# Attention and mixture-of-experts layer on eight cores: attention logits made for two slots at a time in the halves of two PSUM banks

## The chip, the cores and the metric

One Trainium2 chip, all 8 cores. Each core computes 4 of the 32 sequences and the cores exchange nothing. The time is the device time of the slowest core in microseconds (us); lower is better.

## The reference, cut to what matters

```python
# x: (32, 256, 128); 16 heads of 8; clip distance R = 64
x = x + attention(layernorm(x))
x = x + ffn(layernorm(x))

# attention
dist = clip(idx[None, :] - idx[:, None], -R, R) + R
score = einsum('bhqd,bhkd->bhqk', q, k) + einsum('bhqd,qkd->bhqk', q, rel_emb_k[dist])
attn = softmax(score, axis=-1)
ctx = einsum('bhqk,bhkd->bhqd', attn, v) + einsum('bhqk,qkd->bhqd', attn, rel_emb_v[dist])
out = ctx @ W_out + b_out

# ffn: 8 experts, the top 2 by a gate, all 8 are computed and weighted
output = sum_n weights[n] * ((silu(x @ w0[n]) * (x @ w1[n])) @ wo[n])
```

Everything is float32.

## The kernel before

**Slots.** The work of attention on a core is cut into 64 slots: 4 sequences (b) x 2 halves of the heads (a unit, u) x 8 blocks of 32 queries (n, `UH` = 8). A slot makes a logits tile of 128 rows (32 queries x 4 heads) by 256 keys for each of two groups of heads (`g2` = 0, 1). Every engine has its own program, a loop over the slots, written out by hand; semaphores alone join them. Within a slot each engine takes its jobs in the fixed order given here.

**TensorE, slot s** (loop at the end of the tensor program): (1) `scores(s)`: two full products q x k (L513), one for each g2, then 8 small relative products of 64 rows by 32 columns (L522; every float32 product stands as two entries in the trace, and they are 72 to 192 keys wide by the block n). The two g2 lie in the two banks of a pair. The pair is `s_b` for all slots from 28 on; before that the odd slots use the pair `h_b`, so that two slots' logits can be alive. (2) `context(hu)` in every fourth slot (9, 13, 17, ...; always odd): probabilities times values, products of 32 columns (L571, L574, L577), in the right half of the bank `rt_b`. (3) `chain(2s)`: jobs between, which lead from one sequence to the next (transpose of x, projection, stacks and spreads of q and k, output projection, gate). They all use one bank `lx_b`, and `lx_free` waits until the one before has been read out. Their place is a half slot (hs = 2s or 2s + 1), kept in tables (`STACK`, `SPREAD`, `CX`, ...). (4) from slot 28 (`FFN_SLOT`) on, one half of an expert: in even slots `hidden(j, 0)`, in odd slots `hidden(j, 1)` (6 products each, L598 to L600) and then `output` of the expert before (8 products, L612). (5) `band_transposes(s - 5)` (L547, `LB` = 5). (6) `chain(2s + 1)`. (7) `transposes(s - LT)`, 4 transposes of the probabilities (L534), with `LT` = 1.

**What these wait for.** `scores(s)` waits until the logits that were last in its banks have gone through the exponential. `context(hu)` in slot 4hu + 9 waits among others for the read-out `rT` of `band_transposes(4hu + 3)`, which TensorE issued in the slot just before. `hidden(j, 1)` waits for `gated(j - 1)` on VectorE, since both use the bank `h_b[1]`; `output(j)` waits for `gated(j)`.

**VectorE, slot s**: `max_of(s)` (L961, one reduce over both g2, it needs `scores(s)`), `take_context` before slot 28, `chain(2s)` (among others `take_spread` L905 and `residual` L980 to L987), then from slot 28 in even slots `gated` (L1042) and `add_expert` (L1053), in odd slots `silu` (L1036), then before slot 28 `take_rT` (L1061), and `chain(2s + 1)`.

**ScalarE, slot s**: in odd slots from 28 on `tanh` (L839), then `softmax(s)` (L808, two exponentials, they need `max_of(s)`), `take_context` from slot 28 (L832), `chain(2s)`, `take_rT` from slot 28 (L824), `chain(2s + 1)`, `take_pT(s - LT)` (L816, it needs the transposes).

**The queue of SyncE (SP)**: the band of relative values is cut out by a way through DRAM. In slot s the queue issues `store_p(s)` (L299: one DMA, it needs both exponentials of slot s), and in even slots then `load_prel` of the two slots before (L309: four DMAs; they wait until the two stores of these slots have landed). `band_transposes` of the even block waits for these four. The waits stand in the queue in order: what is behind them waits too.

**GpSimd**: `build_a2`, `mask_far(s - LT)` and the splitting of the weights; it has the least to do.

After slot 63 the rest of the experts follows, two halves of an expert a slot in the end.

```python
def logits(slot):
    return HP if slot < FFN_SLOT and slot % 2 else SP_
...
for slot in range(SLOTS + 1):
    if slot < UH * NU:
        store_p(slot)
    t = slot - 1
    if 0 <= t < UH * NU and t % 2 == 1:
        load_prel(t // UH, t % UH - 1)
```

Of the kernel before, what the change touches and what calls it, by code (L numbers as in the profile page):

```python
# [44 lines left out]
LT, LB = 1, 5  # L46
# [42 lines left out]
def layer_program(nc, x, w_qkv, small, sel_in, ek_win, pick_in, w0, w1, wo, out):  # L89
    ctx = ExitStack()  # L90
    with ctx:
# [48 lines left out]
        nmax = sb("nmax", [P, 2, NG])  # L140
# [39 lines left out]
        def logits(slot):  # L180
            return HP if slot < FFN_SLOT and slot % 2 else SP_

        def before_on_logits(slot):
            return next((i for i in range(slot - 1, -1, -1) if logits(i) is logits(slot)), None)
# [84 lines left out]
        def _(sp):  # L269
# [163 lines left out]
        def _(pe):  # L433
# [3 lines left out]
            lx_taken = []  # L437

            def lx_free():
                for taken, count in lx_taken:  # L440
                    pe.wait_ge(taken, count)
                lx_taken.clear()

            def rows_T(b):
                lx_free()
                pe.wait_ge(s_xn, b * 2 + 2)
                for c in range(NC):
                    last = tr(LX[:, P * c:P * c + P], xn[:, c, :], ident)
                last.then_inc(s_xnT_ps, 1)
                lx_taken.append((s_xnT, b + 1))  # L450

            def project(b, o=LX):
# [4 lines left out]
                if o is LX:  # L457
                    lx_taken.append((s_qk32, b * 2 + 2))

            def stack(b, g, o=LX):  # L460
# [8 lines left out]
                if o is LX:  # L469
                    lx_taken.append((s_stk[g], b + 1))  # L470

            def spread(u, k, o=LX):
# [11 lines left out]
                if o is LX:  # L484
                    lx_taken.append((s_a1, 2 * u + k + 1))

            def values(b):
                for c in range(NC):
                    last = mm(LX[:, D * c:D * c + D], xnT[:, P * c:P * c + P], wqkv_sb[:, 2 * D:3 * D],
                              start=True, stop=True)  # L490
                last.then_inc(s_v_ps, 1)
                lx_taken.append((s_v, b + 1))

            def scores(slot):
                u, n = divmod(slot, UH)
                b, half = divmod(u, UB)
                o = logits(slot)
# [12 lines left out]
                if before_on_logits(slot) is not None:  # L510
                    pe.wait_ge(s_exp, NG * (before_on_logits(slot) + 1))
                for g2 in range(NG):
                    mm(o[:, g2, 0:S], a2[:, u % 2, g2, QS * n:QS * n + QS, :].rearrange("p q h -> p (q h)"),  # L513
                       qk[:, b % 2, 2 * half + g2, 1, :], start=True, stop=True)
                c = n // HU
                for i in range(4):
                    oct_ = 4 * n + i
                    k0, j0, width = (0, 120 - 8 * oct_, 8 * oct_ + R + 8) if c == 0 else \
                        (8 * oct_ - R, 0, S + R - 8 * oct_)
                    for g2 in range(NG):  # L520
                        rows = slice(R * g2, R * g2 + R)
                        last = mm(o[32 * i:32 * i + 32, g2, k0:k0 + width],  # L522
                                  a1[rows, u % 2, oct_, :, :].rearrange("p q h -> p (q h)"),
                                  ek[rows, c, j0:j0 + width], start=False, stop=True, skip_group_check=True)
                last.then_inc(s_s, 1)

            def transposes(t):
                v, n = divmod(t, UH)
                pe.wait_ge(s_exp, NG * (t + 1))
# [51 lines left out]
            def hidden(j, i):  # L581
# [12 lines left out]
                else:  # L594
                    pe.wait_ge(s_exp, NG * FFN_SLOT)
# [27 lines left out]
            rows_T(0)  # L623
# [9 lines left out]
            def st_pre(hs):  # L633
                if hs in ROWS_T:
                    rows_T(ROWS_T[hs])
                if hs in PROJECT:
                    lx_free()
                    project(PROJECT[hs])
                if hs in STACK:
                    lx_free()  # L640
                    stack(*STACK[hs])
                if hs in VALUES:
                    lx_free()
                    values(VALUES[hs])
                if hs in SPREAD:
                    lx_free()
                    spread(*SPREAD[hs])
                if hs == FAR_T:
                    lx_free()
                    pe.wait_ge(s_small, 16)  # L650
                    for c in range(NC):
                        last = tr(LX[:, P * c:P * c + P], edge[:, 1 - c, :], ident)
                    last.then_inc(s_far_ps, 1)
                    lx_taken.append((s_farT, 1))
                if hs == FAR_P:
                    lx_free()
                    pe.wait_ge(s_farT, 1)
                    for c in range(NC):
                        last = mm(LX[:, P * c:P * c + P], farT[:, c, :], wout_sb, start=True, stop=True)
                    last.then_inc(s_bo_ps, 1)  # L660
                    lx_taken.append((s_bout, 1))

            def st_post(hs):
                if hs in CX:
                    b, c = CX[hs]
                    lx_free()
                    pe.wait_ge(s_cT, b * 4 + 3 + c)
                    for g in range(4):
                        last = tr(LX[:, P * g:P * g + P], cT[:, g, P * c:P * c + P], ident)
                    last.then_inc(s_cx_ps, 1)  # L670
                    lx_taken.append((s_cn, b * 2 + c + 1))
                if hs in CN_T:
                    b = CN_T[hs]
                    lx_free()
                    pe.wait_ge(s_cn, b * 2 + 2)
                    for c in range(NC):
                        last = tr(LX[:, P * c:P * c + P], cn[:, c, :], ident)
# [518 lines left out]
```

## Time and profile before

| what | us |
|---|---|
| median of 3 runs | 272.92 |
| lowest, highest | 272.11, 275.52 |
| the profiled execution: its time | 272.51 |
| the profiled execution: span from first to last instruction, slowest core (core 2) | 270.7 |
| spans of the 8 cores in it | 268.0 to 270.7 |

In that execution TensorE is busy for 247.8 us of the span (92%), VectorE for 176.2, ScalarE for 142.3, GpSimd for 89.0. Times in the rows below are from the span's start on core 2. Slot 0 begins at 17.9 us, slot 28 (the first with an expert's work) at 94.99, slot 63 at 217.3; what follows is the tail. A matmul's shown duration is longer than the distance to the next one, as they overlap; the chain of waits shows distances.

### The profile page before, as it was taken

The numbers are of one execution on the slowest core, as the hardware profiler recorded it, in microseconds if no ns is written. First come the engines' busy times: TensorE is split into PE (matmuls) and PEld (weight loads), VectorE is DVE, ScalarE is ACT, GpSimd is POOL, SyncE is SP. The second block draws the span as 40 slices with busy tenths as digits, with TensorE's granted clock in tenths as the row PEclk, the third lists the DMA queues.
The fourth block names the chain that finished last, engine by engine and source line by source line (L and its number), as shares of the span: only waits on it lengthen the run. The fifth ranks groups of instructions, "written<-read, shape, count | busy, mean of one in ns | idle before, by whom it ended". The sixth has DMA issues, their size and how long they took to land.

```text
span 270.7 us, 8901 instructions; the slowest of 8 cores (268.0 to 270.7 us)
## 1 busy us (share of the span) xinstructions
PE 247.8 (92%) x3470; PEld 209.1 (77%) x3470; DVE 176.2 (65%) x422; ACT 142.3 (53%) x321; POOL 89.0 (33%) x159
## 2 busy tenths in 40 slices
PE   6759979998898898999999999999999999888993
PEld 2337657786677687888998898888988889877993
DVE  4977754575576679447674686365657555379883
ACT  1135654746456475756575757575757572322220
POOL 4506999698022344702123154311111210010000
PEclk9765888999999999999999999999999999999999
DMA  6993543543455454434353444444444442000000
GB/s 120 268 281 107 114 102 74 116 118 71 101 107 118 87 105 80 75 71 91 63 91 59 88 91 96 75 90 90 73 76 88 92 92 41 2 0 4 19 2 19
DMA packets 42473, 23.40 MB, mean 86 GB/s; under 512 B 8512, under 2 KB 41664, under 8 KB 42432
## 3 DMA queue, kind: packets, MB, share of 16 engines
q1 hardware_dynamic: 42432, 22.84, 39.8%
q8 instruction: 28, 0.46, 0.8%
q14 instruction: 13, 0.11, 0.3%
HBM read 13.19 MB, written 9.63 MB: 84 GB/s over the span
## 4 chain that ended last, share of the span: by engine, by line
PE 68%; DMA 11%; DVE 10%; SPq 4%; issue 4%; ACT 2%; DVEq 0%; ACTq 0%
PE o_b L612 11%; PE pt_b L534 7%; PE s_b L522 6%; DMA pscr<-prob 6%; PE h_b L598 5%; PE rt_b L571 5%; PE s_b L513 4%; DMA prel<-pscr 4%; PE h_b L600 4%; PE h_b L599 4%; PE rt_b L547 4%; SPq L309 4%; PE rt_b L574 2%; DVE nmax L961 2%; PE lx_b L465 2%
## 5 line engine op out<-in xcount | busy, mean ns | idle before, releaser
L961 DVE TENSOR_REDUCE nmax<-s_b 128x2 f32<-128x512 f32 x50 | 34.5, 689 | 41.7 <-PE s_b L522 41.6
L808 ACT ACTIVATE prob<-s_b,nmax 128x256 f32<-128x256 f32 x100 | 42.0, 471 | 35.5 <-DVE nmax L961 35.5
L375 POOL TENSOR_TENSOR pm<-pT,tri 128x256 f32<-128x256 f32 x32 | 23.4, 732 | 91.6 <-ACT pT L816 89.7
L816 ACT ACTIVATE pT<-pt_b 128x512 f32<-128x512 f32 x64 | 38.3, 599 | 12.6 <-PE pt_b L534 11.2
L534 PE MATMUL pt_b<-small_sb,prob 128*128 128x128 f32 x256 | 39.8, 280 | 0.0
L612 PE MATMUL o_b<-wo_sb,ffn 128*128 128x128 f32 x256 | 34.2, 276 | 3.5 <-DVE resid L1053 3.4
L361 POOL TENSOR_TENSOR a<-qk,head 128x256 fp32r<-128x256 f32 x56 | 32.6, 614 | 10.1 <-ACT qk L748 10.1
L612 PEld LDWEIGHTS o_b<-wo_sb,ffn 128*128 128x128 f32 x256 | 31.2, 191 | 4.5 <-DVE ffn L1042 3.7
L598 PE MATMUL h_b<-xw_hi,w_hi 128*128 128x256 f32 x100 | 31.8, 318 | 0.0
L534 PEld LDWEIGHTS pt_b<-small_sb,prob 128*128 128x128 f32 x256 | 31.1, 146 | 0.4 <-issue 0.2
L547 PE MATMUL rt_b<-small_sb,prel 128*128 128x128 f32 x128 | 25.2, 279 | 4.2 <-DMA prel<-pscr 3.5
L824 ACT ACTIVATE rT<-rt_b 128x256 f32<-128x256 f32 x41 | 15.7, 384 | 25.2 <-PE rt_b L547 25.2
L513 PE MATMUL s_b<-qk,a 128*128 128x256 f32 x100 | 24.8, 330 | 3.8 <-DVE qk L955 3.4
L600 PE MATMUL h_b<-xw_hi,w_lo 128*128 128x256 f32 x100 | 28.2, 282 | 0.0
L599 PE MATMUL h_b<-xw_lo,w_hi 128*128 128x256 f32 x100 | 28.0, 280 | 0.0
L522 PE MATMUL s_b<-ek,a 64*32 64x72 f32 (+15 forms) x800 | 23.3, 291 | 0.0
L571 PE MATMUL rt_b<-pT,val 128*32 128x128 f32 x512 | 20.4, 275 | 1.8 <-issue 1.0
L839 ACT ACTIVATE ffn<-h_b 128x512 f32<-128x512 f32 x25 | 15.0, 601 | 11.2 <-PE h_b L600 11.2
L547 PEld LDWEIGHTS rt_b<-small_sb,prel 128*128 128x128 f32 x128 | 15.4, 142 | 6.7 <-issue 5.6
L598 PEld LDWEIGHTS h_b<-xw_hi,w_hi 128*128 128x128 f32 x100 | 18.8, 188 | 2.2 <-issue 0.7
L1036 DVE SCALAR_TENSOR_TENSOR ffn<-ffn,h_b 128x512 f32<-128x512 f32 x25 | 17.0, 681 | 5.2 <-ACT ffn L839 5.2
L1053 DVE SCALAR_TENSOR_TENSOR resid<-o_b,wf,resid 128x128 f32<-128x128 f32 x64 | 19.3, 343 | 1.3 <-PE o_b L612 1.3
(157 smaller groups left out, 489.6 us busy)
## 6 DMA issues: line engine op xcount, KB each, us to landing
prel<-pscr SPq DMA_DIRECT2D x128, 64.0 KB, 2.9
pscr<-prob SPq DMA_DIRECT2D x32, 160.0 KB, 3.0
pscr<-prob SPq DMA_DIRECT2D x16, 128.0 KB, 3.1
pscr<-prob SPq DMA_DIRECT2D x16, 96.0 KB, 3.1
prob<-w SPq DMA_DIRECT2D x1, 1024.0 KB, 11.1
ffn<-w SPq DMA_DIRECT2D x1, 1024.0 KB, 13.5
resid<-x SPq DMA_DIRECT2D x4, 128.0 KB, 5.9
out<-resid SPq DMA_DIRECT2D x4, 128.0 KB, 2.5
```

The costliest lines, as they stand in the source:

```text
L513: mm(o[:, g2, 0:S], a2[:, u % 2, g2, QS * n:QS * n + QS, :].rearrange("p q h -> p (q h)"), qk[:, b % 2, 2 * half + g2, 1, :], start=True, ...
L522: last = mm(o[32 * i:32 * i + 32, g2, k0:k0 + width], a1[rows, u % 2, oct_, :, :].rearrange("p q h -> p (q h)"), ek[rows, c, j0:j0 + width ...
L534: last = tr(PT[:, S * g2 + P * kc:S * g2 + P * kc + P], prob[:, v % 2, n, g2, P * kc:P * kc + P], ident)
L547: last = tr(RT[:, P * g2:P * g2 + P], prel[:, n, g2, :], ident)
L571: mm(o_of(g2, m), val[:, b % 2, kc, UH * half + GH * g2 + m, :], pT[:, k, :, g2, kc, m, :], start=(kc == 0), stop=False)
L598: mm(o_m, w01_hi[:, i, e, cols], xw_hi[:, b % 2, :], start=True, stop=False)
L599: mm(o_m, w01_hi[:, i, e, cols], xw_lo[:, b % 2, :], start=False, stop=False)
L600: last = mm(o_m, w01_lo[:, i, e, cols], xw_hi[:, b % 2, :], start=False, stop=True)
L612: last = mm(OB[:, D * c:D * c + D], act_of[j % RING][:, S * m + P * c:S * m + P * c + P], wo_sb[:, e, m, :], start=(m == 0), stop=(m == NM ...
L808: f(prob[:, u % 2, n, g2, :], logits(slot)[:, g2, 0:S], ACT.Exp, bias=nmax[:, slot % 2, g2:g2 + 1], scale=1.0).then_inc(s_exp, 1)
L816: f(pT[:, hu % 2, hp, :, :, :, :].rearrange("p x c h q -> p (x c) h q"), PT[:, :].rearrange("p (a q h) -> p a h q", a=NG * NC, h=GH), ACT. ...
L961: V.tensor_reduce(nmax[:, slot % 2, :], logits(slot)[:, :, 0:S], AX.X, ALU.max, negate=True).then_inc(s_mx, 1)
```

## The change

Logits of slots s and s + 1 (s even) are made together in slot s. Each bank of the pair `s_b` holds one g2, the left half slot s, the right half slot s + 1. First come the four full products, then the 16 relative ones in one run. The pair `h_b` is no longer used for logits.

- `scores(s)`, s even, waits for all four exponentials of the pair before (`s_exp >= NG * slot`).
- VectorE: `max_of(s, 0)` at the head of slot s (both slots of g2 = 0), then `chain(2s)`, then `max_of(s, 1)`, then the rest of slot s as before. Nothing of it in odd slots.
- ScalarE: `softmax(s, 0)` in slot s behind `chain(2s)`, `softmax(s, 1)` in slot s + 1 behind `tanh` and `take_context` and ahead of `chain`. Two exponentials each, of the same size as before.
- SP: both stores in odd slots, then at once the four loads of the same two slots.
- `LT` = 2: the transposes of the probabilities, their read-out and `mask_far` come a slot later.
- Before slot 28 the jobs between use `lx_b` at even half slots and `h_b[1]` at odd ones; each bank has its own list of waits. From half slot 57 on they all use `lx_b`.

```diff
-LT, LB = 1, 5
+LT, LB = 2, 5
...
-        def logits(slot):
-            return HP if slot < FFN_SLOT and slot % 2 else SP_
+        def on_lx(hs):
+            return hs % 2 == 0 or hs > 2 * FFN_SLOT
+
+        def chain_bank(hs):
+            return LX if on_lx(hs) else HP[:, 1, :]
...
             def store_p(s):
                 u, n = divmod(s, UH)
-                sp.wait_ge(s_exp, NG * (s + 1))
+                sp.wait_ge(s_exp, NG * (s - s % 2 + 2))
...
             for slot in range(SLOTS + 1):
-                if slot < UH * NU:
+                if slot < UH * NU and slot % 2:
+                    store_p(slot - 1)
                     store_p(slot)
-                t = slot - 1
-                if 0 <= t < UH * NU and t % 2 == 1:
-                    load_prel(t // UH, t % UH - 1)
+                    load_prel(slot // UH, slot % UH - 1)
...
             def scores(slot):
...
-                if before_on_logits(slot) is not None:
-                    pe.wait_ge(s_exp, NG * (before_on_logits(slot) + 1))
-                for g2 in range(NG):
-                    mm(o[:, g2, 0:S], a2[:, u % 2, g2, QS * n:QS * n + QS, :].rearrange("p q h -> p (q h)"),
-                       qk[:, b % 2, 2 * half + g2, 1, :], start=True, stop=True)
+                if slot > 0:
+                    pe.wait_ge(s_exp, NG * slot)
+                for i in range(2):
+                    for g2 in range(NG):
+                        mm(SP_[:, g2, S * i:S * i + S],
+                           a2[:, u % 2, g2, QS * (n + i):QS * (n + i) + QS, :].rearrange("p q h -> p (q h)"),
+                           qk[:, b % 2, 2 * half + g2, 1, :], start=(i == 0), stop=True, skip_group_check=True)
                 c = n // HU
-                for i in range(4):
-                    oct_ = 4 * n + i
+                for k in range(2):
+                    for i in range(4):
+                        oct_ = 4 * (n + k) + i
...
-                last.then_inc(s_s, 1)
+                last.then_inc(s_s, 2)
...
             for slot in range(SLOTS):
-                if slot < UH * NU:
+                if slot < UH * NU and slot % 2 == 0:
                     scores(slot)
...
-                if slot < UH * NU:
-                    softmax(slot)
                 hu, rest = divmod(slot - LB - HU, HU)
                 if rest == 0 and 0 <= hu < NU * NC and slot >= FFN_SLOT:
                     take_context(hu)
+                if slot < UH * NU and slot % 2 == 1:
+                    softmax(slot - 1, 1)
                 chain(2 * slot)
+                if slot < UH * NU and slot % 2 == 0:
+                    softmax(slot, 0)
                 if FFN_SLOT <= slot < UH * NU + LB:
                     take_rT(slot - LB)
...
-            def max_of(slot):
-                dve.wait_ge(s_s, slot + 1)
-                if slot >= 2:
-                    dve.wait_ge(s_exp, NG * (slot - 1))
-                V.tensor_reduce(nmax[:, slot % 2, :], logits(slot)[:, :, 0:S], AX.X, ALU.max,
-                                negate=True).then_inc(s_mx, 1)
+            def max_of(slot, g2):
+
+                dve.wait_ge(s_s, slot + 2)
+                if slot >= 4:
+                    dve.wait_ge(s_exp, NG * (slot - 2))
+                V.tensor_reduce(nmax[:, slot // 2 % 2, g2, :], SP_[:, g2, :].rearrange("p (i k) -> p i k", i=2), AX.X,
+                                ALU.max, negate=True).then_inc(s_mx, 1)
...
             for slot in range(SLOTS):
-                if slot < UH * NU:
-                    max_of(slot)
+                if slot < UH * NU and slot % 2 == 0:
+                    max_of(slot, 0)
...
                 chain(2 * slot)
+                if slot < UH * NU and slot % 2 == 0:
+                    max_of(slot, 1)
                 for h in HALVES.get(slot, []):
```

## Rows read from the trace of the kernel before

**Rows 1.** Busy time by stretch on core 2: span, then each engine with its instructions
```profile
120.00:150.00 30.00, 29.96 (x455) 26.14 (x454) 19.37 (x43) 19.22 (x45) 6.18 (x10) 1.00 0.41 80
...
240.00:270.00 30.00, 24.54 (x202) 23.70 (x202) 23.41 (x65) 6.18 (x12) 0.82 (x2) 1.00 0.04 10
```

**Rows 2.** The chain that ended last, by line, from 50 to 100 us
```profile
by line: DMA pscr<-prob 25.3%; DMA prel<-pscr 16.1%; SPq L309 15.8%; issue 6.0%; PE s_b L522 4.6%; DVE nmax L961 4.5%; PE pt_b L534 4.5%; ACT prob L808 3.0%; PE rt_b L547 2.9%; PE s_b L513 2.5%; PE rt_b L571 2.2%; PE lx_b L465 1.7%; PE lx_b
```

**Rows 3.** SP's queue in order of time: start, time until the group's last issue ended
```profile
41.33 0.94 SPq L299 DMA_DIRECT2D pscr<-prob  x2
...
49.98 1.87 SPq L309 DMA_DIRECT2D prel<-pscr  x4
...
55.53 1.74 SPq L309 DMA_DIRECT2D prel<-pscr  x4
...
60.30 4.72 SPq L309 DMA_DIRECT2D prel<-pscr  x4
...
88.26 1.75 SPq L309 DMA_DIRECT2D prel<-pscr  x4
```

**Rows 4.** DMA issues by line: count, size each, median us from issue to landing
```profile
pscr<-prob SPq DMA_DIRECT2D x32, 160.0 KB, 3.0
```

**Rows 5.** The chain in order of time, TensorE: start, distance to the next piece
```profile
94.99 0.24 PE s_b L513 x2
...
106.28 0.29 PE s_b L522 x8
...
113.08 0.57 PE rt_b L571 x16
...
113.98 0.44 PE rt_b L571 x16
...
114.75 0.37 PE lx_b L448 x2
...
120.24 0.49 PE s_b L522 x16
...
124.74 0.32 PE lx_b L481
...
125.41 0.12 PE h_b L598
...
130.57 0.89 PE o_b L612 x8
131.47 0.22 PE rt_b L547 x2
131.69 0.44 PE pt_b L534 x4
```

**Rows 6.** One line's instructions, all slots on s_b: duration min/median/max, first and last start
```profile
L513 PE MATMUL s_b<-qk,a x100: 278/362/562, 17.9 to 217.5; 128*128 128x256 f32 x100
```

**Rows 7.** Timeline around the context of slot 25: start, duration, idle before in brackets
```profile
84.53 0.38 PE L547 MATMUL rt_b<-small_sb,prel 128*128 128x128 f32 x2
...
84.73 0.42 DVE L980 TENSOR_TENSOR resid<-lx_b,resid 128x256 f32<-128x256 f32 x1
...
85.87 0.39 DVE L1061 COPY rT<-rt_b 128x256 f32<-128x256 f32 x1
...
86.47 0.64 PE L571 MATMUL rt_b<-pT,val 128*32 128x128 f32 x16 [0.51 <-ACT pT L816]
```

**Rows 8.** Costliest groups on the page: busy us, mean ns, idle before and its releaser
```profile
L961 DVE TENSOR_REDUCE nmax<-s_b 128x2 f32<-128x512 f32 x50 | 34.5, 689 | 41.7 <-PE s_b L522 41.6
L808 ACT ACTIVATE prob<-s_b,nmax 128x256 f32<-128x256 f32 x100 | 42.0, 471 | 35.5 <-DVE nmax L961 35.5
...
L816 ACT ACTIVATE pT<-pt_b 128x512 f32<-128x512 f32 x64 | 38.3, 599 | 12.6 <-PE pt_b L534 11.2
```

**Rows 9.** Single lines of VectorE: duration min/median/max in ns, first and last start
```profile
L1042 DVE TENSOR_TENSOR ffn<-ffn,h_b x25: 654/677/699, 105.7 to 262.9; 128x512 f32<-128x512 f32 x25
...
L905 DVE TENSOR_TENSOR a<-lx_b,oct x14: 1056/1100/1132, 30.9 to 186.0; 128x512 f32<-128x512 f32 x14
```

More of the change, by code:

```diff
@@ L434, in _, with take, bank_free, rows_T @@
             mm, tr = nc.tensor.matmul, nc.tensor.transpose
[L437 to L445, printed above, removed]
+            taken_of = {False: [], True: []}
+            def take(hs, done, count):
+                taken_of[on_lx(hs)].append((done, count))
+            def bank_free(hs):
+                waits = taken_of[on_lx(hs)]
+                for done, count in waits:
+                    pe.wait_ge(done, count)
+                waits.clear()
+                return chain_bank(hs)
+            def rows_T(b, o):
                 pe.wait_ge(s_xn, b * 2 + 2)
                 for c in range(NC):
-                    last = tr(LX[:, P * c:P * c + P], xn[:, c, :], ident)
+                    last = tr(o[:, P * c:P * c + P], xn[:, c, :], ident)
                 last.then_inc(s_xnT_ps, 1)
-                lx_taken.append((s_xnT, b + 1))
-            def project(b, o=LX):
+            def project(b, o):
                 pe.wait_ge(s_xnT, b + 1)
@@ L456, in project, with stack @@
                 last.then_inc(s_qk_ps, 1)
-                if o is LX:
-                    lx_taken.append((s_qk32, b * 2 + 2))
-            def stack(b, g, o=LX):
+            def stack(b, g, o):
                 pe.wait_ge(s_hi, b + 1)
@@ new lines, in scores @@
+                for k in range(2):
+                    for i in range(4):
+                        oct_ = 4 * (n + k) + i
+                        k0, j0, width = (0, 120 - 8 * oct_, 8 * oct_ + R + 8) if c == 0 else \
+                            (8 * oct_ - R, 0, S + R - 8 * oct_)
+                        for g2 in range(NG):
+                            rows = slice(R * g2, R * g2 + R)
+                            last = mm(SP_[32 * i:32 * i + 32, g2, S * k + k0:S * k + k0 + width],
+                                      a1[rows, u % 2, oct_, :, :].rearrange("p q h -> p (q h)"),
+                                      ek[rows, c, j0:j0 + width], start=False, stop=True, skip_group_check=True)
@@ L594, in hidden @@
                 else:
-                    pe.wait_ge(s_exp, NG * FFN_SLOT)
+                    for done, count in taken_of[False]:
+                        pe.wait_ge(done, count)
                 for m in range(NM):
@@ L622, in _ @@
             pe.wait_ge(s_id, 16)
-            rows_T(0)
+            rows_T(0, LX)
+            take(0, s_xnT, 1)
             pe.wait_ge(s_wqkv, 16)
@@ L680, in st_post @@
                 if hs in OUT_PROJ:
                     b = OUT_PROJ[hs]
-                    lx_free()
+                    o = bank_free(hs)
                     pe.wait_ge(s_cnT, b + 1)
                     for c in range(NC):
-                        last = mm(LX[:, P * c:P * c + P], cnT[:, P * c:P * c + P], wout_sb, start=True, stop=True)
+                        last = mm(o[:, P * c:P * c + P], cnT[:, P * c:P * c + P], wout_sb, start=True, stop=True)
                     last.then_inc(s_op_ps, 1)
-                    lx_taken.append((s_x1, b + 1))
+                    take(hs, s_x1, b + 1)
@@ L696, in st_post @@
                 if hs in GATE:
                     b = GATE[hs]
-                    lx_free()
+                    o = bank_free(hs)
                     pe.wait_ge(s_xs, b + 1)
                     for c in range(NC):
-                        last = mm(LX[:, NE * c:NE * c + NE], xs[:, P * c:P * c + P], gate_sb, start=True, stop=True)
+                        last = mm(o[:, NE * c:NE * c + NE], xs[:, P * c:P * c + P], gate_sb, start=True, stop=True)
                     last.then_inc(s_g_ps, 1)
-                    lx_taken.append((s_lg, b + 1))
+                    take(hs, s_lg, b + 1)
@@ L795, in chain, with softmax @@
                 st_post(hs)
-            def softmax(slot):
+            def softmax(slot, g2):
                 u, n = divmod(slot, UH)
-                act.wait_ge(s_mx, slot + 1)
-                if u >= 2:
-                    act.wait_ge(s_pt_ps, UH * (u - 2) + n + 1)
+                act.wait_ge(s_mx, slot + g2 + 1)
+                if u >= 2 and g2 == 0:
+                    act.wait_ge(s_pt_ps, UH * (u - 2) + n + 2)
                     act.wait_ge(s_pw[n // 2], (u - 1) * 32)
-                if slot == UH:
+                if slot == UH and g2 == 0:
                     act.wait_ge(s_part, 2 * NE)
@@ L806, in softmax @@
                     act.wait_ge(s_selr, NG + 1)
-                for g2 in range(NG):
-                    f(prob[:, u % 2, n, g2, :], logits(slot)[:, g2, 0:S], ACT.Exp,
-                      bias=nmax[:, slot % 2, g2:g2 + 1], scale=1.0).then_inc(s_exp, 1)
+                for i in range(2):
+                    f(prob[:, u % 2, n + i, g2, :], SP_[:, g2, S * i:S * i + S], ACT.Exp,
+                      bias=nmax[:, slot // 2 % 2, g2, i:i + 1], scale=1.0).then_inc(s_exp, 1)
             def take_pT(t):
```

130 lines of the change are left out of this document (59 added, 71 removed).

## The prediction

> **What bounds the kernel now.** I first split the span at the slots. Slot 28 starts at 94.99 us [rows 5], slot 0 at 17.9 and slot 63 at about 217.3 [rows 6]. So slots 0 to 28 take 77.1 us, 2.75 a slot or 5.5 a pair, and slots 28 to 63 take 122.3 us for 35, 3.5 a slot or 7.0 a pair.
>
> From slot 28 on TensorE is the bound: it is busy for 29.96 of 30 us between 120 and 150 [rows 1]. What it issues costs time there, and what others do costs nothing as long as it comes in time.
>
> Before slot 28 it is another thing. The chain of waits from 50 to 100 us stands for 57% on the way through DRAM: the stores 25.3%, the loads 16.1%, the issue of the loads 15.8% [rows 2]. The queue of SP shows why: four loads take 1.74 to 1.87 us to issue, once 4.72, the next store can be issued only then, and the next four loads wait until it has landed, 3.0 us [rows 3, 4]. That is 1.75 + 0.1 + 3.0 = 4.85 us a pair at the least; from 49.98 to 88.26 there are seven periods, 5.47 each [rows 3]. TensorE's own work is little below that, so both matter.
>
> The tail from 218 us on has no logits (24.54 of 30 us busy [rows 1]); the change leaves its order alone. I count it at nothing.
>
> **What goes away on TensorE.** (a) A run of 8 relative products takes 0.29 to 0.49 us by its width, with what follows kept out till the last is through [rows 5]. From block to block the run grows with the width of its last product, 72 to 192 keys: 120 keys more are 0.20 us more, so 0.12 us of the 0.29 is width and 0.17 is a cost of each run. One run of 16 saves it once: 0.17 a pair. (b) The first full product behind such a run takes 0.32 in place of 0.12 (rows 5, L481 against L598): 0.20, saved once in pairs where no context follows. Where a context follows, it is itself of 32 columns and takes 0.57 in place of 0.44 [rows 5]; after the change it comes behind full products, and I assume that it pays the same. From slot 28 on there are 18 pairs, 9 with a context in their odd slot: 18 x 0.17 + 9 x 0.20 = 4.9 us. Were (a) nothing, 1.8 would be left; were the context's entry free too, 6.1.
>
> The Trainium skill, TensorEngine Tiling (Array Packing), section Key Properties, says that a change of tiling mode drains the array. By it both the context's entry and its exit stay, as assumed; the 0.32 against 0.12 agrees [rows 5].
>
> **What comes in its place: slots are no longer alike.** The even slot now holds both logits: 4 x 0.12 + about 0.60 = 1.08 us. Then hidden 6 x 0.12 plus 0.20 = 0.92, band 0.22, transposes 0.44 [rows 5]: 2.67 us without jobs between. The odd slot has 0.72 + 0.89 + 0.22 + 0.44 = 2.27, with a context 1.67 more (113.08 to 114.75 [rows 5]). I walk through one pair from its start at 0, with 0.15 us from the last product's start to the reader, and each reduce 0.69, exponential pair 0.84, rT 0.39, pT 0.60, gated 0.68, spread 1.1 [rows 7 to 9].
>
> (c) VectorE: reduce g2 = 0 from 1.24 to 1.93, reduce g2 = 1 to 2.64, gated to 3.34. TensorE wants to issue hidden(j, 1), which needs that gated, at 2.67: it waits for 0.75. Before, the one reduce in the even slot was through by 1.5 and gated by 2.2, against an odd slot that began with 0.65 of logits after 3.3: no wait. Behind hidden(j, 1) stand output, band and transposes, all of it. A context (1.67) in front hides this wait, so only the other 9 pairs pay. Jobs between lengthen both sides. Where VectorE has the spread in front of the second reduce (slots 30, 46) gated ends at 4.4 and TensorE comes at 3.6: 0.9 each. Slots 38 and 54 (context rows against two small jobs): 0.4 each; 42 and 58: 0.45 each, the exponentials of the pair included; 50: 0.8; 62: 0.7; 34 has the projection in front and pays nothing. Sum 5.0 us.
>
> (d) The context in odd slots needs rT of the band transposes issued just before. So far the logits (0.65) lay between and hid the copy. Even so slot 25 shows the wait: band at 84.53, VectorE held by the residual and its sums until 85.87, rT to 86.26, context at 86.47 with 0.51 idle [rows 7] (the row names pT, which was read out earlier; rT is what ended last). Now only the transposes (0.44) lie between. ScalarE has rT behind the chain job and the exponentials of g2 = 0, which end at 1.93 + 0.03 + 0.84 = 2.80, so rT is there at 3.2 and the context would start at 2.67: 0.5. With a stack's read-out (0.6) ahead of the exponentials 0.7, with a spread or output projection in TensorE's own slot 0.2. Four pairs at 0.7, four at 0.2, one at 0.6: 4.2 us over the 9 pairs.
>
> (e) All four exponentials must be through at the next pair's start. The last two start on ScalarE behind pT (3.8) and tanh (4.4) and end at 5.25; a bare pair without context lasts 4.94, but none of the pairs is bare once (c) has delayed it. Nothing beyond (c).
>
> Slots 28 to 63: -4.9 + 5.0 + 4.2 = +4.3 us. Bounds: each wait falls away where an engine comes 0.5 us sooner than in my walk, and then -6.1 is left; if all 9 of each kind wait for 0.9, it is 16.2 - 1.8 = +14.
>
> **Slots 0 to 27.** SP: the second store was issued under the shadow of the first one's landing. Now the loads wait for both, and it is issued first: two stores take 0.94, so the second is 0.47 later [rows 3]. The least period becomes 0.47 + 3.0 + 0.1 + 1.75 = 5.3; with the excess of today (5.47 - 4.85 = 0.6) it is 5.9. For it speaks that no store is in flight when loads are issued, which may take the excess away. The engines' loop is as near: logits live in one pair of banks, so a pair can't start before the four exponentials. VectorE has rT too, behind both reduces: context pairs come to 5.5 to 7.5 us (the wait of (d) is 0.7 to 1.8 here), the others to 4.3 to 4.9, about 5.6 in the mean. I take 5.65 against 5.47, over 12 pairs +2.2 us. Bounds 5.3 and 6.1: -2 and +7.5.
>
> The second bank for the jobs between: nearly all of TensorE's jobs stand at even half slots (only the values at odd ones), so it parts almost nothing. Zero, and at most the few tenths of us that values now wait. The transposes a slot later: they have to be there four slots on at the earliest need. Zero; if not, (d) grows. GpSimd's mask moves with them and is idle for most of the time.
>
> The Trainium skill, DMA: Bandwidth & Descriptors, under Where the ~2 us actually goes, says that most of the fixed cost of a small DMA is the receipt of its last write. By that the landing would stay near its value when two stores are in flight together, as I assume; the median of 3.0 us [rows 4] holds both cases.
>
> **Sum.** 4.3 + 2.2 = +6.5 us on the profiled execution's 272.5 (span 270.7 and 1.8 around it; the median of the runs is 272.9, 0.4 above): 279.0 us, 2.2% above the median. That leaves the first pairs out, which start one behind the other; their cost is inside the bounds of slots 0 to 27.
>
> **Rivals.** (A) The waits of (c) and (d) come out at about half, since TensorE, once late, finds the next one ready: -4.9 + 4.6, and SP as today: 272.5 to 275, say 273.5. For it: both waits were worked out from a synchronous start, and busy VectorE (19.4 of 30 us) and ScalarE (19.2) leave room [rows 1]. Against: both stand in the fixed order of the programs, and slot 25 shows one already. (B) The other side: faster. The reduce and exponentials of a pair come in one block, the stores find them ready, and the loads never queue behind a store in flight: period 5.3 before slot 28, -2; and beyond it gated comes ahead of its hidden, so -4.9 stays whole: 265.6. It decides where gated's end, 3.34 in the walk, falls below 2.67. Against it: two reduces and gated are 2.06 us by themselves and can't start before 1.2. (C) SP's queue becomes the whole bound of the first part at 6.0 us a pair and more: +6.4 there, 283. For it: 4.72 us for one set of loads [rows 3]. Against: the excess had stores in flight.
>
> That the change doesn't do what it says isn't a case: both slots' logits come out of one step in the code.
>
> **Chances.** The forecast 0.38; (A) 0.36; (B) 0.12; (C) 0.14. A measurement of this kernel can tell about 2% from no change, that is 5.5 us. Faster by over 2%: 0.12. Within 2%: 0.43, (A) and the lower edge of the forecast. Slower: 0.45, the rest. The forecast's own range is 275 to 283. The range reaches into (A) and (C), with the edge of (B) left out: 269 to 285.
>
> **What would show it.** After: runs of 32 relative entries (16 products) with one 0.32 behind them; TensorE idle or stretched before L598 in h_b[1] in odd slots released by gated (L1042), and before the context (L571) by rT; fewer than 29.9 of 30 us busy in the middle; loads of SP 5.6 us apart before slot 28; slot 28 at about 97 and the last logits (slot 62) at about 221. Wrong if TensorE stays at 29.9 of 30 there (then (c) and (d) fail), or if slot 28 comes before 95.

## The result and the profile after

The changed kernel takes 280.5 us, the median of 4 runs (lowest 279.86), against 273.25 for the kernel before on the same chip: ratio 1.0256, 95% interval 1.0195 to 1.0317. So it is slower; that it is slower by more than 2% is likely, not certain, as the interval reaches just below. Forecast were 279.0, slower, in a range of 269 to 285. One of the 4 runs took 299.03 us with the cores of one die at a lower granted clock; the ratios leave such runs out, and for x_rt, whose profiled execution was of this kind, the parts below are medians of the other die's four cores. The profiled execution has a span of 278.5 us on its slowest core, core 6. What follows cuts the span at the starts of the logits of slots 0, 28 and 62, as the median over the eight cores of each profiled execution:

| us | slots 0 to 28 | slots 28 to 62 | slot 62 to the end |
|---|---|---|---|
| before | 76.3 | 120.0 | 56.0 |
| after | 81.7 | 120.6 | 56.8 |
| difference | +5.4 | +0.6 | +0.8 |
| forecast | +2.2 | +4.3 for slot 28 to the end | |

The sign and the sum hold, but the loss sits in another part than forecast. Of the signs named ahead, slot 28 was forecast at about 97 us and slot 62 at about 221; on core 6 they start at 101.0 and 221.7, in the median over the cores at 98.2 and 218.9.

**Middle.** Busy time by stretch, after (span, then TensorE, its weight loads, VectorE, ScalarE, GpSimd, granted clock), the answer to [rows 1]:

```profile
120.00:150.00 30.00, 29.22 (x466) 26.57 (x456) 18.34 (x41) 18.90 (x45) 5.89 (x10) 1.00 0.43 82
```

TensorE was busy for 29.96 of 30 us; now 0.7 us more are missing. Who waited for whom from 97 to 225 us: engine and line waited, for whom, us in total, times, longest (PE is TensorE's products, PEld its weight loads).

```profile
PEld rt_b L572 <- issue: 4.7, 9, 0.8
...
PEld h_b L600 <- DVE ffn L1052: 3.1, 5, 0.8
PE rt_b L572 <- issue: 2.8, 9, 0.6
...
PE h_b L600 <- DVE ffn L1052: 1.9, 5, 0.5
```

The two waits of the forecast are there by name: all 9 contexts wait (2.8 us), and hidden(j, 1) waits for gated (L1052) 5 times (1.9 us). From slot 28 to 62 TensorE's idle time is 4.6 to 4.8 us on every core, against 1.0 to 1.1 before. The chain of waits, after, shows both (start, distance to the next piece):

```profile
104.66 0.37 issue
105.03 0.65 PE rt_b L572 x16
...
106.00 0.44 PE rt_b L572 x16
...
111.48 0.67 DVE nmax L971
112.16 0.60 DVE ffn L1052
112.76 0.04 issue
112.81 0.39 PE h_b L600
...
115.81 0.55 PE s_b L523 x28
...
117.02 0.32 PE h_b L600
...
123.71 0.76 PE s_b L523 x32
```

The first four answer to the walk of (d) and the next to (c). In slot 30 the second reduce runs from 111.48, gated behind it, and only then hidden at 112.81. What "issue" hides at 104.66 is told by the timeline of the same stretch (start, duration, idle before):

```profile
103.84 0.38 PE L548 MATMUL rt_b<-small_sb,prel 128*128 128x128 f32 x2
...
104.43 0.39 ACT L831 ACTIVATE rT<-rt_b 128x256 f32<-128x256 f32 x1
...
105.03 0.65 PE L572 MATMUL rt_b<-pT,val 128*32 128x128 f32 x16 [0.37 <-issue]
```

rT ends at 104.82 (104.43 + 0.39) and the context starts 0.2 us later. In [rows 7] the same wait came from a residual on VectorE; here rT stands behind ScalarE's exponentials, which run from 103.72 to 104.55 (the shown times of two jobs on one engine overlap a little). The chain's runs of relative products answer to [rows 5]: 0.55 for blocks 0 and 1, where the two runs before took 0.33 and 0.38, and 0.76 for blocks 2 and 3 (0.43 and 0.49).

**The first part.** SP's queue, after (core 6), the answer to [rows 3]:

```profile
50.48 1.77 SPq L311 DMA_DIRECT2D prel<-pscr  x4
52.34 0.89 SPq L301 DMA_DIRECT2D pscr<-prob  x2
56.26 1.88 SPq L311 DMA_DIRECT2D prel<-pscr  x4
58.24 0.90 SPq L301 DMA_DIRECT2D pscr<-prob  x2
62.02 3.05 SPq L311 DMA_DIRECT2D prel<-pscr  x4
...
95.00 1.75 SPq L311 DMA_DIRECT2D prel<-pscr  x4
```

Both stores follow the loads at once and the next loads come 3.8 to 3.9 us after the first store starts. From 50.48 to 95.00 there are seven periods, 6.4 us each, against 5.47 on core 2 before; core 6 is the longest of the eight, and in the median over the cores the same seven take 6.0 each against 5.5. The median over all stores in the kernel is shorter than before, 2.4 in place of 3.0 us from issue to landing [rows 4]:

```profile
pscr<-prob SPq DMA_DIRECT2D x32, 160.0 KB, 2.4
```

So the stores land sooner in the whole, and the period still grows. The chain of waits of the same part shows the engines' loop next to it (after, core 6):

```profile
58.20 0.63 PE s_b L523 x13
...
59.46 0.09 DVE a L914
...
60.37 0.67 DVE nmax L971
61.04 0.34 DVE rT L1071
61.38 0.04 issue
61.43 0.44 PE rt_b L548 x2
...
64.79 0.41 issue
65.20 0.64 PE rt_b L572 x16
```

The relative products end, VectorE does the first reduce, the spread, the second reduce and rT in this order, and only then TensorE goes on with the next band transposes. On core 6 the queue and this loop stand in turn on the path. Core 5 of the same execution has neither a DMA nor an issue of SP in its chain from slot 0 to 28, and it still takes 78.9 us there, more than any core before (74.5 to 78.3).

Where the loop waits is told by TensorE's idle time in front of the contexts and of the full products of the logits (from the page of the kernel before, then of the changed one: busy us, mean ns, idle before):

```profile
L571 PE MATMUL rt_b<-pT,val 128*32 128x128 f32 x512 | 20.4, 275 | 1.8 <-issue 1.0
```

```profile
L572 PE MATMUL rt_b<-pT,val 128*32 128x128 f32 x512 | 20.7, 275 | 9.2 <-ACT pT L823 4.6
L512 PE MATMUL s_b<-qk,a 128*128 128x256 f32 x128 | 24.7, 318 | 3.6 <-DVE qk L964 3.4
```

Before slot 28 the five contexts (slots 9 to 25) make TensorE idle for 0.9 to 1.1 us in sum on the cores of the kernel before, and for 5.6 to 5.8 on all cores of the changed one: 4.6 of the 5.4 us. The wait of logits for the exponentials of the pair before, which is what one pair of banks could cost directly, is 0.2 us (3.4 of the 3.6 are for q and k ahead of the first slot). And the idle time in front of the band transposes that wait for loads did not grow: 2.3 to 5.2 us by core before, 0 to 4.5 after. Here is the context of slot 25 after (core 6), to be laid beside [rows 7]:

```profile
90.31 0.38 PE L548 MATMUL rt_b<-small_sb,prel 128*128 128x128 f32 x2
...
91.66 0.66 DVE L971 TENSOR_REDUCE nmax<-s_b 128x2 f32<-128x512 f32 x1
...
92.23 0.41 DVE L1071 COPY rT<-rt_b 128x256 f32<-128x256 f32 x1
...
92.86 0.64 PE L572 MATMUL rt_b<-pT,val 128*32 128x128 f32 x16 [1.73 <-ACT pT L823]
```

VectorE has the residual and its sums, then the second reduce, and only then rT, which ends at 92.64; the context starts 0.2 us later, as it does in all five (the row names pT again, which ended 0.7 us earlier). The idle time is 1.73 us where it was 0.51. What the queue costs and what this order costs was then tried.

### The profile page after: what moved, and what is told of

The parts are those of the page before. It is cut to its first block, busy times and chain, and to the rows that moved or that the text cites. A ratio compares the mean times of both kernels' runs of the same rounds, so it can differ in the third digit from the quotient of the medians.

```text
span 278.5 us, 8875 instructions; the slowest of 8 cores (273.8 to 278.5 us)
## 1 busy us (share of the span) xinstructions
PE 243.4 (87%) x3470; PEld 210.2 (75%) x3470; DVE 172.9 (62%) x422; ACT 140.7 (51%) x321; POOL 89.1 (32%) x159
## 4 chain that ended last, share of the span: by engine, by line
PE 69%; DVE 11%; issue 8%; DMA 5%; ACT 4%; SPq 2%; DVEq 0%; ACTq 0%
PE o_b L614 10%; PE s_b L523 8%; PE pt_b L535 8%; PE s_b L512 6%; PE rt_b L572 6%; PE h_b L600 5%; PE rt_b L548 4%; PE h_b L602 4%; PE h_b L601 3%; DMA pscr<-prob 3%; DVE nmax L971 2%; PE rt_b L575 2%; DVE ffn L1052 2%; PE lx_b L467 2%; ACT prob L815 2%
## 5 line engine op out<-in xcount | busy, mean ns | idle before, releaser
L971 DVE TENSOR_REDUCE nmax<-s_b 128x2 f32<-128x512 f32 x64 | 42.7, 683 | 54.9 <-PE s_b L523 54.9
L815 ACT ACTIVATE prob<-s_b,nmax 128x256 f32<-128x256 f32 x128 | 53.6, 476 | 29.7 <-DVE nmax L971 29.7
L535 PEld LDWEIGHTS pt_b<-small_sb,prob 128*128 128x128 f32 x256 | 30.3, 144 | 1.6 <-ACT prob L815 0.9
L523 PE MATMUL s_b<-ek,a 64*32 64x104 f32 (+15 forms) x1024 | 24.6, 299 | 0.0
L572 PEld LDWEIGHTS rt_b<-pT,val 128*32 128x32 f32 x512 | 13.4, 109 | 12.5 <-issue 12.5
L512 PEld LDWEIGHTS s_b<-qk,a 128*128 128x128 f32 x128 | 18.5, 203 | 4.8 <-issue 3.8
```

Source lines behind the costliest of these rows:

```text
L512: mm(SP_[:, g2, S * i:S * i + S], a2[:, u % 2, g2, QS * (n + i):QS * (n + i) + QS, :].rearrange("p q h -> p (q h)"), qk[:, b % 2, 2 * half ...
L523: last = mm(SP_[32 * i:32 * i + 32, g2, S * k + k0:S * k + k0 + width], a1[rows, u % 2, oct_, :, :].rearrange("p q h -> p (q h)"), ek[rows ...
L535: last = tr(PT[:, S * g2 + P * kc:S * g2 + P * kc + P], prob[:, v % 2, n, g2, P * kc:P * kc + P], ident)
L572: mm(o_of(g2, m), val[:, b % 2, kc, UH * half + GH * g2 + m, :], pT[:, k, :, g2, kc, m, :], start=(kc == 0), stop=False)
L815: f(prob[:, u % 2, n + i, g2, :], SP_[:, g2, S * i:S * i + S], ACT.Exp, bias=nmax[:, slot // 2 % 2, g2, i:i + 1], scale=1.0).then_inc(s_ex ...
L971: V.tensor_reduce(nmax[:, slot // 2 % 2, g2, :], SP_[:, g2, :].rearrange("p (i k) -> p i k", i=2), AX.X, ALU.max, negate=True).then_inc(s_ ...
```

## The experiments

All edits are against the changed kernel unless said. The parts are medians over the cores as above. Q stands for the theory that SP's queue made the first part slow, E for the one that the engines' loop did.

### x_spb: only the order of SP's queue, in the kernel before

```diff
-                sp.wait_ge(s_exp, NG * (s + 1))
+                sp.wait_ge(s_exp, NG * (s - s % 2 + 2))
...
-                if slot < UH * NU:
-                    store_p(slot)
-                t = slot - 1
-                if 0 <= t < UH * NU and t % 2 == 1:
-                    load_prel(t // UH, t % UH - 1)
+                if slot < UH * NU and slot % 2:
+                    store_p(slot - 1)
+                    store_p(slot)
+                    load_prel(slot // UH, slot % UH - 1)
```

> The kernel before with only the order of SP's queue changed: both stores in odd slots, once all four exponentials of the two slots are through, then the four loads. Compute is untouched. Theory Q (the slots before 28 got slower through SP's queue, since the second store no longer goes out under the landing of the first): loads 5.9 to 6.4 us apart before slot 28 in place of 5.47, slot 28 at 99 to 101 us in place of 95, time 276 to 279. Rival E (the engines' loop over one pair of banks made them slower): loads stay at 5.5, slot 28 at 95 to 96, time 272 to 274.

Ratio to before 1.0114 (1.0081 to 1.0146), 277.1 us. Slots 0 to 28 take 78.0 us (+1.7), the others 120.0 and 56.0 as before. So the order of SP's queue alone costs 3.1 us of the time, which is the slowest core's, and 1.7 in the median over the cores: the time lies in the window of Q, slot 28 (97.8 us on the slowest core) between the two windows. It is part of the loss, not all of it. The single cores lie from 73.9 to 81.6 us, so the median is uncertain, and they follow the clock: the four from 73.9 to 77.3 us were granted 0.93 to 1.00 of it from 17 to 92 us, the four from 78.7 to 81.6 us 0.86 to 0.91.

### z_fb and z_fa: loads that don't wait for the stores, in both kernels

```diff
-            return bass.AP(pscr.tensor, n * NG * P * PW + h * PW + 1, ...
+            return bass.AP(w0.tensor, n % 6 * NG * P * PW + h * PW + 1, ...
...
-                sp.wait_ge(s_pw[n // 2], v * 32 + 32)
-                if v == 0:
-                    sp.wait_ge(s_pmargin, 16 * 4)
-                else:
+                if v > 0:
```

The stores stay, and the loads still stand behind them in SP's queue; what goes is the wait for the landing. The relative part of the values is computed from other data of the same size.

> The kernel before, the loads of the band read from a weight tensor of the input in place of the scratch tensor, so that they need not wait for the stores (the relative part of the values is therefore wrong data, same sizes and counts). Theory Q (the stores' landing in SP's series bounds the slots before 28): slot 28 at 89 to 92 us in place of 95, time 267 to 270. Theory E (the engines' loop lies as near): slot 28 at 93 to 95, time 272 to 274.

> The changed kernel with the same edit: loads that don't wait for the stores. Its distance to the kernel before with this edit is what the engines' loop over one pair of banks costs, without the queue. Theory Q: both come to the same slot 28 (within 1 us) and the rest of the difference is 1 us. Theory E: slot 28 stays 3 us or more behind that of the edited kernel before, at 96 us or later, and the time is 276 to 278.

z_fb: ratio 0.9874 (0.9773 to 0.9976), 270.5 us; slots 0 to 28 take 73.3 us, 3.0 less than before. z_fa: ratio 1.0129 (1.0050 to 1.0207), 276.9 us; slots 0 to 28 take 79.7. The waits for landing are worth 3.0 us in the kernel before and 2.1 in the changed one. By itself z_fb comes nearer to Q than to E (270.5 us; slot 28 at 92.7 on the slowest core, 90.5 in the median): these waits do bound part of the kernel before. But they don't make the difference. With them gone in both, the changed kernel is still 6.4 us behind in this part, slot 28 is at 96.8 in the median, and no core of z_fa has a DMA or an issue of SP in its chain from slot 0 to 28. (In z_fb 34 of these 73 us of the chain lie on GpSimd, on every core: that engine is the next bound of the kernel before there. In z_fa it has no part in the chain.) Theory E holds: it is the order of work on the engines that makes the first part slower. TensorE is idle in front of the five contexts for 5.6 to 5.7 us in z_fa and 1.1 in z_fb, as with the waits; for the exponentials of the pair before it waits 0.2 us, so the one pair of banks is not what holds it. Nor is the clock: core 5 of z_fa was granted 1.00 from 18 to 97 us and took 78.9, while no core of z_fb took more than 74.9, at 0.92 to 0.96. TensorE's busy time from 50 to 90 us in z_fb (core 2) and then in z_fa (core 0):

```profile
50.00:90.00 40.00, 36.29 (x645) 29.23 (x644) 26.06 (x56) 21.66 (x48) 20.86 (x36) 0.96 0.47 101
```

```profile
50.00:90.00 40.00, 33.99 (x607) 27.39 (x587) 25.48 (x57) 23.12 (x52) 19.25 (x32) 1.00 0.43 97
```

With free loads, and at a granted clock of 1.00 against 0.96, TensorE of the changed kernel is still busy for 2.3 us less of these 40.

### x_actq and x_bactq: the stores on ScalarE's queue

```diff
             for slot in range(SLOTS + 1):
                 if slot < UH * NU and slot % 2:
-                    store_p(slot - 1)
-                    store_p(slot)
                     load_prel(slot // UH, slot % UH - 1)
...
                     softmax(slot - 1, 1)
+                    store_p(slot - 1)
+                    store_p(slot)
```

> The changed kernel with the two stores issued from ScalarE's queue, right behind the exponentials of g2 = 1; SP is left with the loads. Theory Q: the series store, landing, load, store is broken (stores no longer wait behind loads), slot 28 at 94 to 96 us in place of 99 to 101, time 273 to 276. Rival E: slot 28 stays at 99 or later and the time at 279 to 281.

1.0208 (1.0136 to 1.0279), 280.3 us; slots 0 to 28 take 81.0, slots 28 to 62 121.4. Nothing gained that can be told from the noise; the time is that of E.

x_bactq is the same for the kernel before, one store behind each `softmax(slot)`.

> The kernel before with the stores issued from ScalarE's queue behind each slot's exponentials. Theory: the series load issue, store, landing of 4.85 us and more a pair bounds it before slot 28, and is broken: slot 28 at 88 to 92 us in place of 95, time 266 to 271. Rival: the issue on ScalarE (0.4 us each) delays exponentials and read-outs by as much: 272 to 275.

1.0130 (1.0077 to 1.0184), 277.8 us: slower, by less than 2%. The parts are 77.6, 123.8 and 56.0. Here is what one store costs on ScalarE (timeline, x_bactq):

```profile
116.27 0.86 ACT L807 ACTIVATE prob<-s_b,nmax 128x256 f32<-128x256 f32 x2
117.16 0.37 ACTq L727 DMA_DIRECT2D pscr<-prob  x1
117.58 0.39 ACT L831 ACTIVATE cT<-rt_b 128x256 f32<-128x256 f32 x1 [0.44 <-PE rt_b L567]
```

0.37 us a store, in front of read-outs that TensorE waits for: 3.8 us more from slot 28 to 62, with TensorE idle for 3.3 to 3.4 us in front of the contexts there, 0.2 at most before. So these two don't tell whether the queue was the bound, since they put its price somewhere else. It is the rival's mechanism in x_bactq, at a larger price than I had given it. z_fb and z_fa are the clean form of the question.

### x_gated, x_rt, x_both and y_both: the order on VectorE and ScalarE

x_gated moves `gated` ahead of the second reduce:

```diff
                 chain(2 * slot)
+                for h in HALVES.get(slot, []):
+                    if h % 2 == 0 and h > 0:
+                        gated(h // 2 - 1)
                 if slot < UH * NU and slot % 2 == 0:
                     max_of(slot, 1)
                 for h in HALVES.get(slot, []):
-                    if h % 2 == 0 and h > 0:
-                        gated(h // 2 - 1)
                     for j in WO_AFTER.get(h - 1, []):
```

x_rt moves rT ahead in the slots before a context; x_both has both edits. The edit of x_rt:

```diff
                 chain(2 * slot)
+                if slot % 2 == 0 and FFN_SLOT <= slot < UH * NU + LB:
+                    take_rT(slot - LB)
                 if slot < UH * NU and slot % 2 == 0:
                     softmax(slot, 0)
-                if FFN_SLOT <= slot < UH * NU + LB:
+                if slot % 2 == 1 and FFN_SLOT <= slot < UH * NU + LB:
                     take_rT(slot - LB)
...
                 chain(2 * slot)
+                if LB <= slot < FFN_SLOT and slot % 4 == 0:
+                    take_rT(slot - LB)
                 if slot < UH * NU and slot % 2 == 0:
                     max_of(slot, 1)
...
-                if LB <= slot < FFN_SLOT:
+                if LB <= slot < FFN_SLOT and slot % 4:
                     take_rT(slot - LB)
```

> The changed kernel with gated alone ahead of the second reduce. If the waits for gated are what remains from slot 28 on (9 pairs), slots 28 to 62 take 1.5 to 3 us less than 121 and the time is 278 to 279. Rival: the exponentials of g2 = 1, now later, hold the next pair and nothing is gained.

1.0239 (1.0157 to 1.0321), 279.5 us; slots 28 to 62 take 119.7, 1.0 less than the changed kernel. Less than expected, but on every core (119.6 to 119.8). The time itself can't be told from the changed kernel's.

> The changed kernel with rT alone read out earlier in the slots ahead of a context (ScalarE ahead of the exponentials of g2 = 0, before slot 28 VectorE ahead of the second reduce). If contexts wait for rT: 1.5 to 3 us less from slot 28 on and 1 to 2 before, 276.5 to 278.5. Rival: the exponentials behind it come late instead, 280.

1.0146 (1.0042 to 1.0249); slots 28 to 62 take 119.6, 1.0 less, and slots 0 to 28 79.3. TensorE's idle time in front of the first five contexts falls from 5.6 to 3.4 us, as it does in x_both.

> The changed kernel with gated ahead of the second reduce on VectorE, and in the slots ahead of a context the read-out rT ahead of the exponentials of g2 = 0 (ScalarE, from slot 28 on) or of the second reduce (VectorE, before it). Theory W (waits of TensorE on gated and rT cost 5 us from slot 28 on): slots 28 to 62 take 116 to 118 us in place of 121, time 275 to 277. Rival: the late second reduce and exponentials hold the next pair's logits instead, and the time stays within 1 us of the changed kernel.

1.0100 (1.0020 to 1.0181), 277.2 us; the parts are 79.5, 118.7 and 56.7. From slot 28 to 62 the gains add up, 1.9 us, less than the 3 to 5 expected, and this part is now 1.3 us faster than before the change. In the first part 2.2 us are gone in the median. The core of each that waited for no load (core 5 of both) has 77.9 against 78.9, so rT behind the second reduce is worth 1.0 to 2.2 of the 5.4 us there. Who waited, x_both, from 97 to 225 us:

```profile
PEld rt_b L572 <- issue: 3.8, 9, 0.6
PE rt_b L572 <- issue: 1.9, 9, 0.3
PEld h_b L600 <- DVE ffn L1054: 0.3, 2, 0.2
```

The wait for gated is nearly gone (0.2 us in the weight loads) and the contexts' is down from 2.8 to 1.9, which is 0.2 for each of the nine.

y_both differs from x_both in one place: before slot 28 rT goes ahead of the second reduce in all even slots (`slot % 2` for `slot % 4`).

> As the kernel with gated and rT moved ahead (x_both: 1.0% above before, slot 28 at 97 to 99 us), but before slot 28 VectorE takes rT ahead of the second reduce in every even slot, not only in those ahead of a context. Theory E (before slot 28 the next band transposes wait for an rT that stands behind both reduces): slot 28 at 95 to 97, time 274.5 to 276. Theory Q (SP's queue alone): no change, 277.

1.0151 (1.0094 to 1.0208), 277.8 us; the first part takes 80.8, not less than the 79.5 of x_both. The rT of these slots, by which I had explained the chain at 61.04, is not by itself what sets the loop: with it first, the second reduce is late, and TensorE's wait for the exponentials grows from 0.2 us to 0.5 to 1.0.

y_bothq is y_both with the stores on ScalarE's queue.

> y_both with the stores issued from ScalarE's queue. If the engines' loop and SP's queue lie on top of each other, so that either alone frees little (stores on ScalarE's queue alone gave nothing), both together free what each hid: slot 28 at 92 to 95 us, time 270 to 273. If the queue never was a bound: as y_both.

1.0168 (1.0111 to 1.0224), 278.8 us, first part 80.0. What the two hid was not freed; but the price of the stores on ScalarE is in it too.

### x_split: the one run of relative products taken apart

```diff
-                for i in range(2):
-                    for g2 in range(NG):
-                        mm(SP_[:, g2, S * i:S * i + S], ...
                 c = n // HU
                 for k in range(2):
+                    for g2 in range(NG):
+                        mm(SP_[:, g2, S * k:S * k + S], ...
                     for i in range(4):
```

> The changed kernel with the one run of relative products taken apart again: full products and relative products of slot s, then those of slot s + 1, all still in the even slot. If a run costs 0.17 us and the return to full products 0.20, TensorE has 0.3 to 0.37 us more a pair: slots 28 to 62 take 5 to 6 us more and the time is 285 to 287. Rival: TensorE waits in these slots anyway and hides it, 280 to 282.

1.0573 (1.0501 to 1.0646), 290.8 us. The parts are 86.1, 126.4 and 57.1: 4.3, 5.7 and 0.3 more than the changed kernel. The middle is as expected; the time is above the window, since the first part pays too. The chain of x_split has the return to full products in it:

```profile
122.35 0.23 PE s_b L512 x2
122.58 0.33 PE s_b L521 x15
122.91 0.43 PE s_b L512 x2
123.34 0.38 PE s_b L521 x16
```

Two full products take 0.23 behind full ones and 0.43 behind the run, 0.20 more; the runs take 0.33 + 0.38 against 0.55 in one. That is 0.36 a pair by the rows and 5.7 / 17 = 0.34 by the parts. TensorE's idle time from slot 28 to 62 is the same as in the changed kernel, 4.7 us, so all of it is in the products themselves.

### x_lx: all jobs between on one bank again

```diff
-            return hs % 2 == 0 or hs > 2 * FFN_SLOT
+            return True
```

> The changed kernel with all jobs between on the one bank lx_b again. Only values and the few jobs at odd half slots ever used the second bank, so nothing is expected: 279.5 to 281.5 and slots 0 to 28 within 1 us of the changed kernel. Rival (the second bank pays for part of the loss): 282 or more.

1.0209 (1.0135 to 1.0284), 280.7 us against 280.5; slots 28 to 62 take 120.7. The first part takes 83.7 against 81.7, outside the 1 us expected, with the cores of the two from 82.0 to 85.3 and from 78.9 to 84.0, which overlap. No effect on the time can be told.

## Why the prediction was right, and which of its terms were not

- **The bound.** TensorE from slot 28 on: right, the 0.36 us a pair that x_split puts on it shows as 0.34 in the parts. Slots 0 to 28: the chain of waits stands for 57% on the way through DRAM [rows 2], but taking the landing waits away gained 3.0 us of 76.3. That share is core 2's: from slot 0 to 28 it is 10 us on core 0 and 59 on core 6, while the parts of these cores are 76.0 and 78.3. The prediction took the queue and the engines' loop as equally near; the share of a chain is no price, and most of what the change cost lay in the loop.
- **(a) and (b), the merged run: -4.9 us.** Right in kind, and near in size. x_split costs 5.7 us over 17 pairs, but it pays the return of 0.20 in all of them, where the kernel before paid it only in the 8 without a context: 5.7 - 9 x 0.20 = 3.9, against 17 x 0.17 + 8 x 0.20 = 4.5 forecast for these pairs. The context's entry was indeed no cheaper: its first group takes 0.65 us behind full products, against 0.57 behind relative ones in [rows 5].
- **(c) and (d), the waits for gated and rT: +9.2 us.** Right in place and kind, twice too large. TensorE waits 1.9 and 2.8 us, 4.7 in all; (c) came in 5 of the 9 pairs, (d) in all 9 at 0.3 in the mean in place of 0.47. The parts say the same: +0.6 from slot 28 to 62 and 3.9 saved leave 4.5. Moving both jobs ahead gives 1.9 us back. The walk began every pair with all engines at zero; rival (A) had it that TensorE, late once, finds the next result ready. From slot 28 on the size is (A)'s; that this is the reason was not tried by itself.
- **Slots 0 to 28: +2.2 us.** The term that failed, +5.4 measured. I had 5.65 us a pair as a middle between the queue's 5.3 to 5.9 and the loop's 5.6. The loop alone (z_fa) takes 79.7 / 14 = 5.69, so the walk was right for it, and the kernel before without the queue's landing waits 73.3 / 14 = 5.24. But two bounds that lie so close don't give the larger of the two: with the queue in it the changed kernel takes 81.7 / 14 = 5.84. The landing waits add 0.15 a pair to the loop, and 0.21 in the kernel before. The step itself was in the text: the wait of (d), put at 0.7 to 1.8 us for these slots, is 0.4 to 1.7, and its sum over the five contexts, 5.6 us in place of 1.0, is most of the loss. It was averaged into the 5.6 a pair and then set against a queue's period, not against the 5.24 of the old loop.
- **(C), SP's queue as the whole bound at 6.0 us a pair.** On core 6 the period is 6.4, in the median over the cores 6.0, and yet the queue is not the main cause: without its landing waits 6.4 us of difference stay. Its order alone costs 1.7 in the parts and 3.1 in the time (x_spb), in the kernel before; how much of that is left behind the changed loop was not tried apart from the landing waits.
- **(e), second bank, transposes a slot later: zero.** Right for the bank, as far as the time can tell. The later transposes weren't tried alone; before slot 28 TensorE is idle in front of them for 0.5 to 1.0 us, where it never was.
- **The tail: nothing.** It is 0.8 us longer. It begins at slot 62, whose wait for gated I had counted at 0.7 to the middle.

The total, +6.5 against +7.2 of the runs and +6.8 of the parts, comes from two errors of opposite sign, 3.2 us too little before slot 28 and 2.9 too much behind it. That it comes so close is luck. The costliest step of the loop before slot 28 is the context's wait for rT; the second reduce in front of rT is one part of it, worth 1.0 to 2.2 us. What stays open is the rest, 3.4 us of idle time with rT moved ahead, against 1.0 in the kernel before: what else delays rT was not tried. No version tried with this change is faster than the kernel before; x_both is nearest, at 1.0%.

## What to carry to other kernels

Merging two steps to save a switch on the busiest engine also doubles the block in front of every reader and takes away the work that hid their read-outs: walk once through each engine's fixed order and look at what is now issued directly ahead of its consumer. Two loops of nearly the same length on the path add part of both; to price one, free it in both versions (here with loads from other data) before blaming it, and look at the core that the other loop never touched. A long share in the chain of waits says where time is spent, not what is won when it goes.

## What the runs showed of the hardware

A return from products of 64 x 32 to full ones costs 0.20 us (0.43 against 0.23 for two products), and a run of 16 small ones 0.16 us less than two runs of 8. The Trainium skill, TensorEngine Tiling (Array Packing), section Key Properties, states that a change of tiling mode drains TensorE; x_split agrees, with 0.20 us for one return. In x_bactq a store's issue on ScalarE takes 0.37 us, and 34 slots of it make 3.8 us: 0.11 us a slot on the path, the rest hidden. New to me was the size of the last: stores whose issue had cost nothing on SP's queue from slot 28 on cost 1.3% of the time when they were moved to a half-busy engine. In the rows of slot 29 and 25 a matmul that waits for a copy starts 0.2 us after the copy's end (104.82 to 105.03, 92.64 to 92.86).
